# Attention over two-head pairs: one ring of three PSUM banks for maxima, tables and turned maxima; values moved behind scores and maxima

**Profiler page.** How to read it: one execution, slowest core, us unless ns; L and a number is a source line. 1 busy time by engine, 2 the same in 40 slices (tenths; PEclk the granted TensorE clock), 3 DMA queues, 4 the chain that set the end, 5 groups by cost and what they waited for, 6 DMA issues and landing times.

```text
span 789.1 us, 13804 instructions; the slowest of 8 cores (781.0 to 789.1 us)
## 1 busy us (share of the span) xinstructions
PE 674.4 (85%) x4720; PEld 289.9 (37%) x4720; DVE 603.7 (77%) x1660; ACT 455.0 (58%) x591; POOL 292.3 (37%) x364
## 2 busy tenths in 40 slices
PE   2367587875879899999999999999999999999876
PEld 1134345452522433333333333333333333334454
DVE  3676879777476878878878878878878878882795
ACT  3635455442513466667667667667667667657543
POOL 2325343443732333334334334434424424211532
PEclk9779989796955999999999999999999999999988
DMA  7301001103597778678679687688678687600011
GB/s 210 106 4 54 1 27 65 47 31 94 153 277 201 208 218 226 174 218 230 168 227 227 175 221 214 187 224 226 170 228 216 175 233 210 165 1 1 1 54 53
DMA packets 100906, 116.78 MB, mean 148 GB/s; under 512 B 8736, under 2 KB 94052, under 8 KB 100836
## 3 DMA queue, kind: packets, MB, share of 16 engines
q1 hardware_dynamic: 100836, 115.90, 53.4%
HBM read 69.42 MB, written 46.40 MB: 147 GB/s over the span
## 4 chain that ended last, share of the span: by engine, by line
PE 60%; DVE 23%; ACT 6%; issue 5%; POOL 4%; DMA 1%; DVEq 0%; ACTq 0%; POOLq 0%
PE o_bank L1420 16%; PE mx_bank L1358 12%; PE st L1369 10%; PE st L1381 7%; DVE parts L1285 5%; PE st L126 4%; PE tab_bank L1399 3%; DVE late L191 2%; DVE biased L1282 2%; DVE res L336 2%; ACT late L278 1%; PE tab_bank L1406 1%; POOL late L287 1%; PE st L200 1%; ACT early L1208 1%
## 5 line engine op out<-in xcount | busy, mean ns | idle before, releaser
L1228 ACT ACTIVATE late<-st 128x1024 f32<-128x1024 f32 x256 | 262.4, 1027 | 154.2 <-PE st L1381 154.2
L1285 DVE TENSOR_REDUCE parts<-mx_bank 128x1 f32<-128x512 f32 (+3 forms) x512 | 248.9, 502 | 16.8 <-PE mx_bank L1358 13.4
L1358 PE MATMUL mx_bank<-early 55*128 55x512 f16 (+3 forms) x704 | 194.8, 333 | 12.4 <-DVE parts L1285 8.1
L1190 POOL TENSOR_TENSOR early<-early 128x256 f32<-128x256 f32 x128 | 78.8, 615 | 286.0 <-ACT early L1208 283.8
L1381 PE MATMUL st<-early 55*128 55x384 f16 (+3 forms) x896 | 184.1, 290 | 0.0
L1420 PE MATMUL o_bank<-late,early 128*32 128x512 f32 x1024 | 136.4, 605 | 0.1
L1282 DVE CUSTOM_DVE_ANT_0 biased<-mx_bank,early 128x256 bf16<-128x256 f32 (+2 forms) x220 | 98.4, 447 | 45.8 <-PE mx_bank L1358 44.1
L1193 POOL TENSOR_TENSOR early<-early 128x256 f32<-128x256 f32 x128 | 94.2, 736 | 10.0
L1381 PEld LDWEIGHTS st<-early 55*128 55x128 f16 x896 | 51.3, 94 | 112.3 <-issue 112.2
L1369 PE MATMUL st<-ident,early 128*128 128x128 f32 x484 | 90.4, 291 | 2.6 <-ACT late L1228 2.0
L1358 PEld LDWEIGHTS mx_bank<-early 55*128 55x128 f16 x704 | 50.9, 94 | 110.7 <-DVE parts L1285 65.0
(11 more groups left out here) (168 smaller groups left out, 838.6 us busy)
## 6 DMA issues: line engine op xcount, KB each, us to landing
early<-scr_tab SPq DMA_DIRECT2D x88, 384.0 KB, 4.7
scr_tab<-early SPq DMA_DIRECT2D x128, 256.0 KB, 3.5
late<-scr_tab SPq DMA_DIRECT2D x40, 384.0 KB, 5.1
early<-scr_k SPq DMA_DIRECT2D x96, 64.0 KB, 3.9
scr_v<-late SPq DMA_DIRECT2D x4, 1024.0 KB, 4.9
early<-scr_v SPq DMA_DIRECT2D x16, 256.0 KB, 4.2
early<-in_x SPq DMA_DIRECT2D x4, 512.0 KB, 5.6
scr_tab<-early SPq DMA_DIRECT2D x2, 1024.0 KB, 6.9
```

Source lines behind the costliest of these rows:

```text
L1190: pool.tensor_tensor(self.step[:], self.above[:].unsqueeze(1).to_broadcast([P, HP, P]), tail[:, :, P - 1:P].to_broadcast([P, HP, P]), ALU. ...
L1228: act.activation(self.pt[:, s % PTS, :], self.chip.st[s % 2][:], ACT.Exp).then_inc(self.exp_done, 1)
L1285: dve.tensor_reduce(dst[:, kh:kh + 1], cols(far), AX_X, ALU.max, negate=True).then_inc(self.mx_done, 1)
L1358: mm = pe.matmul(chip.mx_bank[hh][:, ca:cb], q[r0:r0 + ROWS, i * P:(i + 1) * P], k[r0:r0 + ROWS, v, j0 + ca:j0 + cb], start=(at == 0), sto ...
```

**Old kernel.**

| what | before |
|---|---|
| time, median of 3 (lowest to highest) | 790.41 us (787.84 to 791.51) |
| the profiled execution's own time | 790.87 us |
| its span (slowest core) | 789.1 us |
| spans of the eight cores | 781.0 to 789.1 us |
| TensorE matmul busy | 674.4 us, 85% |
| VectorE busy | 603.7 us, 77% |
| ScalarE busy | 455.0 us, 58% |
| GpSimd busy | 292.3 us, 37% |
| DMA engines, mean share from 440 to 500 us | 76% |
| TensorE clock granted, 220 to 260 us; 260 to 720 us | 0.58; 1.00 |

**Computes.**

```python
content = jnp.einsum('bhik,bhjk->bhij', q, k) / scale
offsets = jnp.clip(idx[None, :] - idx[:, None], -w, w) + w       # w = 128
rp = jnp.einsum('bhik,rk->bhir', q, Wr) + br
pos = jnp.take_along_axis(rp, jnp.broadcast_to(offsets, (b, h, s, s)), axis=-1)
attn = jax.nn.softmax(content + pos, axis=-1)
out = jnp.einsum('bhij,bhjk->bhik', attn, v)
...
x = x + _L0_attn_b_ref(_layernorm(x, axis=-1), ...)
```

**Change tried.** The bank of the tables and the two banks of the maxima become one ring: every product of maxima, every table and every set of turned maxima takes the next of the three banks, in the order in which TensorE issues them, and waits for the reader of the item three before. The first six tables of pair 0 alternate between the bank of the tables and that of the outputs, as before; the tables of pair 1 did so before and are in the ring now. TensorE issues a step's table ahead of its windows; the products with the values stand mostly at the end of a step, behind scores and maxima, and no longer between the two halves of them. ScalarE copies the outputs of the pass before in step 1 (before: 2), takes the table ahead of the exponential in every step, TensorE turns the outputs at the end of step 2 (before: in 3), and VectorE normalises them in step 2 (before: 4). The queries of pair 1 are loaded in step 8 of pass -2 instead of ahead of it, and the values of each pair in step 11 instead of 3.

```diff
 
-    @staticmethod
-    def values_at(s):
-
-        return {1: [(-1, NTI - 1)], 5: [(0, 0)], 6: [(0, 1)], 8: [(0, 2)], 10: [(0, 3)], 12: [(0, 4)], 14: [(0, 5)],
-                15: [(0, 6)]}.get(s, [])
-
-    def table_bank(self, p, i):
-
-        return self.chip.o_bank if p < 2 and i % 2 == 0 else self.chip.tab_bank
-
-    @staticmethod
-    def tables_before(p, i):
-
-        return p * NTI + i - (1 if p < 2 and i > 0 else 0)
+    VALUES = {(4, 1): (0, 0), (6, 3): (0, 1), (8, 3): (0, 2), (10, 3): (0, 3), (12, 3): (0, 4), (14, 2): (0, 5),
+              (15, 3): (0, 6), (0, 3): (-1, NTI - 1)}
+
+    def plan_banks(self):
+
+        self.at = {}
+        for n in range(-2, self.chip.npairs + 1):
+            for s in range(STEPS):
+                p, w = self.max_of(n, s)
+                if n == -2 and p != 0:
+                    continue
+                if s in self.TURNS and self.on(n + 1):
+                    self.at["row", n + 1, self.TURNS.index(s)] = len(self.at)
+                if s % HP == 1 and self.on(n + 2):
+                    self.at["table", n + 2, s // HP] = len(self.at)
+                if self.on(p):
+                    for hh in range(HP):
+                        self.at["max", p * STEPS + w, hh] = len(self.at)
+        self.order = list(self.at)
+
+    def bank_of(self, *item):
+
+        chip = self.chip
+        if item not in self.at:
+            return (chip.o_bank, chip.tab_bank)[item[2] % 2]
+        return (chip.tab_bank, *chip.mx_bank)[self.at[item] % 3]
+
+    def wait_bank(self, pe, *item):
+
+        if item not in self.at:
+            wait_pos(pe, self.tab_taken, item[2] - 1)
+            return
+        k = self.at[item]
+        if k == 0:
+            pe.wait_ge(self.tab_taken, item[2])
+        if k < 3:
+            return
+        kind, a, b = self.order[k - 3]
+        if kind == "max":
+            pe.wait_ge(self.mx_done, a * HP + b + 1)
+        elif kind == "table":
+            pe.wait_ge(self.tab_taken, a * NTI + b + 1)
+        else:
+            pe.wait_ge(self.mrow_set, a * 2 + b + 1)
...
@@ -1137,8 +1168,9 @@
             sp.wait_ge(chip.x1_done, chip.nu * 2)
             chip.stored(sp, 1)
             load_q(0)
-            load_q(1)
         for s in range(STEPS):
+            if s == 8 and n == -2:
+                load_q(1)
             if s == 0 and n > -2 and self.on(n + 3):
                 if (n + 3) % NPR == 0:
                     chip.stored(sp, (n + 3) // NPR + 1)
@@ -1147,6 +1179,7 @@
             if s == 3 and self.on(n + 2):
                 wait_pos(sp, self.st_ready, n * STEPS)
                 load_k(n + 2)
+            if s == 11 and self.on(n + 2):
                 wait_pos(sp, self.av_done, n * NTI)
...
@@ -1205,29 +1238,25 @@
             act.wait_ge(self.tab_ready, p * NTI + c + 1)
             d, written = self.slot_written(p, c)
             wait_pos(act, self.tab_written[d], written)
-            act.activation(self.tab[c % TGS][:].rearrange("p h r -> p (h r)"), self.table_bank(p, c)[:], ACT.Identity)\
+            act.activation(self.tab[c % TGS][:].rearrange("p h r -> p (h r)"), self.bank_of("table", p, c)[:], ACT.Identity)\
                .then_inc(self.tab_taken, 1)
 
         if n == 0:
 
             act.wait_ge(self.chip.ffn.x_done, self.chip.nu)
         for s in range(STEPS):
-            if s == 2 and self.on(n - 1):
+            if s == 1 and self.on(n - 1):
                 act.wait_ge(self.av_done, n * NTI)
                 act.activation(self.os[:], self.chip.o_bank[:], ACT.Identity).then_inc(self.o_copied, 1)
             if n < 0 and s == SELECT_AT:
                 self.act_select(act, n + NSL)
-            table_here = s % HP == 1 and self.on(n + 2)
-            turned = s - 1 in self.TURNS
-            if table_here and not turned:
+            if s % HP == 1 and self.on(n + 2):
                 take_table(n + 2, s // HP)
             if self.on(n):
                 act.wait_ge(self.st_ready, n * STEPS + s + 1)
 
                 wait_pos(act, self.av_done, n * NTI + (s - PTS) // 2 + 1)
                 act.activation(self.pt[:, s % PTS, :], self.chip.st[s % 2][:], ACT.Exp).then_inc(self.exp_done, 1)
-            if table_here and turned:
-                take_table(n + 2, s // HP)
             yield
...
@@ -1270,14 +1299,16 @@
             near = near_tiles(i, kh)
             far = [j for j in range(kh * NT, (kh + 1) * NT) if j not in near]
             dst = self.parts[i // NT][:, hh, i % NT, :]
+            bank = self.bank_of("max", p * STEPS + w, hh)
 
             def cols(js):
-                return chip.mx_bank[hh][:, (js[0] - kh * NT) * P:(js[-1] + 1 - kh * NT) * P]
+                return bank[:, (js[0] - kh * NT) * P:(js[-1] + 1 - kh * NT) * P]
 
             if kh == 0 and hh == 0:
                 dve.wait_ge(self.win_loaded[i], self.loaded(p + 1))
             dve.wait_ge(self.mx_ready, (p * STEPS + w) * HP + hh + 1)
             if near:
+                wait_pos(dve, self.mx_done, (p * STEPS + w - 1) * HP + hh + 1)
                 b0 = (near[0] - i + 1) * P
...
@@ -1294,7 +1325,7 @@
         def set_mrow(p, h):
             dve.wait_ge(self.mrow_ready, p * 2 + h + 1)
             row = self.qs[p % NQ][:, h * CH:(h + 1) * CH]
-            dve.tensor_tensor(row, chip.tab_bank[:], row, ALU.add).then_inc(self.mrow_set, 1)
+            dve.tensor_tensor(row, self.bank_of("row", p, h)[:], row, ALU.add).then_inc(self.mrow_set, 1)
 
         def normalise(p):
             dve.wait_ge(self.out_ready, p + 1)
@@ -1315,9 +1346,7 @@
             if self.on(p):
                 for hh in range(HP):
                     reduce_maxima(p, w, hh)
-                    if s == 4 and hh == 0 and self.on(n - 1):
-                        normalise(n - 1)
-            elif s == 4 and self.on(n - 1):
+            if s == 2 and self.on(n - 1):
                 normalise(n - 1)
             if self.on(p):
...
@@ -1350,12 +1379,13 @@
             q, k = qs[p % NQ], ks[p % NSL]
             if w == 0 and hh == 0:
                 pe.wait_ge(self.k_loaded[p % NSL], (p // NSL + 1) * 6 * 16)
-            wait_pos(pe, self.mx_done, (p * STEPS + w - 1) * HP + hh + 1)
+            self.wait_bank(pe, "max", p * STEPS + w, hh)
+            bank = self.bank_of("max", p * STEPS + w, hh)
             cut = min(max(i + 1 - kh * NT, 0), NT)
             r0, j0 = hh * HB, kh * NT * P
             runs = [(v, ta * P, tb * P) for v, ta, tb in ((LEFT, 0, cut), (RIGHT, cut, NT)) if ta < tb]
             for at, (v, ca, cb) in enumerate(runs):
-                mm = pe.matmul(chip.mx_bank[hh][:, ca:cb], q[r0:r0 + ROWS, i * P:(i + 1) * P],
+                mm = pe.matmul(bank[:, ca:cb], q[r0:r0 + ROWS, i * P:(i + 1) * P],
                                k[r0:r0 + ROWS, v, j0 + ca:j0 + cb], start=(at == 0), stop=True, skip_group_check=True)
...
@@ -1395,15 +1425,16 @@
 
             if i == 0:
                 pe.wait_ge(self.q_loaded[p % NQ], (p // NQ + 1) * 6 * 16)
-            wait_pos(pe, self.tab_taken, self.tables_before(p, i))
-            pe.matmul(self.table_bank(p, i)[:], qs[p % NQ][:, i * P:(i + 1) * P], self.wt[:], start=True, stop=True)\
+            self.wait_bank(pe, "table", p, i)
+            pe.matmul(self.bank_of("table", p, i)[:], qs[p % NQ][:, i * P:(i + 1) * P], self.wt[:], start=True, stop=True)\
               .then_inc(self.tab_ready, 1)
 
-        def turn_maxima(p, h, tables):
+        def turn_maxima(p, h):
             pe.wait_ge(self.mneg_done, p * 2 + h + 1)
-            pe.wait_ge(self.tab_taken, tables)
+            self.wait_bank(pe, "row", p, h)
+            bank = self.bank_of("row", p, h)
             for t in range(NT):
-                mm = pe.matmul(chip.tab_bank[:, t * P:(t + 1) * P], self.mneg[h][:, t, :], chip.ident_h[:],
+                mm = pe.matmul(bank[:, t * P:(t + 1) * P], self.mneg[h][:, t, :], chip.ident_h[:],
                                start=True, stop=True, skip_group_check=True)
...
@@ -1432,33 +1463,39 @@
                     mm = pe.transpose(chip.o_bank[:, to * P:(to + 1) * P], self.os[:, src * P:(src + 1) * P], chip.ident[:])
             mm.then_inc(self.out_ready, 1)
 
+        def values_here(s, place):
+            if (s, place) in self.VALUES:
+                d, jt = self.VALUES[s, place]
+                if self.on(n + d):
+                    values(n + d, jt)
+
         if n == 0:
             self.pe_before_scores(pe)
         for s in range(STEPS):
             p, w = self.max_of(n, s)
-            turn = s in self.TURNS and self.on(n + 1)
-            if turn:
-                turn_maxima(n + 1, self.TURNS.index(s), min(n + 2, chip.npairs) * NTI + (s // HP if self.on(n + 2) else 0))
+            if s in self.TURNS and self.on(n + 1):
+                turn_maxima(n + 1, self.TURNS.index(s))
+            if s % HP == 1 and self.on(n + 2):
+                table(n + 2, s // HP)
             if self.on(n):
                 if s == 0:
```

(26 more changed lines are left out.)

**Predicted.** TensorE was taken to set the pace. Gains of 1.7 and 0.4 us less 0.8 us gave a net 1.3 us a pass, 18 us over 14 full passes: 772 us, range 761 to 786.

**Outcome.** The kernel now needs 4.0% less time.

| | before | after |
|---|---|---|
| time, median (lowest to highest) | 789.33 us (787.84 to 791.51) | 758.27 us (756.37 to 758.62) |
| ratio, 95% interval | | 0.9598 (0.9578 to 0.9617) |
| span of the profiled core | 789.1 us | 756.8 us |
| first exponential to that of pass 15 | 444.4 us | 414.8 us |
| one pass in the middle (passes 4 to 11) | 29.79 us | 27.83 us |

The kernel is 31 us faster, 4.0%. By the starts of ScalarE's exponentials in the two traces (16 a pass), passes 0 to 14 give 29.6 us, the last one 5.1, the first exponential comes 1.5 us sooner (262.1 for 263.6), and the end takes 4.1 us longer: 29.6 + 5.1 + 1.5 - 4.1 = 32.1, and the spans differ by 32.3. The median of the kernel before is of four runs here, and of three ahead of the prediction.

What follows compares the result with a forecast made beforehand.

Steps and rivals of the forecast that it cites:

- its busy share hides stops: In the passes, TensorE's busy time grants 0.84 us idle a pass but hides short stops, 0.21 us about eight times.
- Nothing is computed less: Over the whole kernel, the change removes no computation; no size was given.
- The third bank's 1.7 us: In every second step, without a table, a third bank changes a 0.21 us stop, about eight times a pass: 1.7 us.
- The 0.4 us of the turned maxima: Once a pass, turned maxima no longer wait behind the table copy in the same bank, 0.60 us on the chain; credited 0.4.
- The 0.8 us taken back: In steps 1 to 3, without values, VectorE has maxima and normalisation and is waited for: 0.8 us a pass lost.
- The loads counted as zero: The prologue's moved loads were taken to be worth zero.
- The strongest way to the other side: Maxima and tables share banks, so late table copies (0.60 us) stop maxima in prologue and 16 passes: 800 us; slower 0.09.

**Why the prediction was wrong.**

Forecast was 772 us, 761 to 786: faster by 18 us, from waits for PSUM banks alone. It came to 758.27 us, 31 us faster, below the range.

- **What sets the pace.** That TensorE paces the passes held, and that its busy share hides stops held too: it rose only from 58.32 to 59.22 of 60 us while the pass fell from 29.79 to 27.83 us. Of the pass before, 2.5 us were waits, counted as what stands above the shortest interval that any run shows between the starts of products of the same kinds; the busy share leaves 0.84.
- **The step that failed: the order of work was taken as costing and giving nothing but time for VectorE.** The sum held waits only, and of the change said "Nothing is computed less". The main cause of the measured outcome is that the ring and the order need each other: the ring with the order of work of before gave a pass of 28.91 us (774.97 us in all), the new order on three fixed banks 29.84 us, which is nothing in the full passes (784.74 us in all, by the last pass), both together 27.83 where the kernel before took 29.79. With the ring in place the order is thus worth 1.08 us a pass, and the ring in the old order 0.88.
- **What the order does.** It makes TensorE's own sequence cheaper: in the old order a pass changed 50 times between products on half the array's rows, products on all rows and the narrow value products, after 41 times, and a follower of another kind starts about 0.1 us later (0.32 us after a pair instead of 0.22; 0.31 after a table instead of 0.23). Changing the tiling mode drains TensorE, says the Trainium skill, "TensorEngine Tiling (Array Packing)", section "Key Properties", and these intervals agree. The shortest intervals between products of the same kinds, added up over a pass, come to 27.30 us in the old order and 26.05 in the new: 1.25 us less, or 1.08 with kinds told apart more coarsely. With VectorE's reductions and ScalarE's exponentials cut down, and the ring in both, the old order took 27.98 us a pass and the new one 26.34: 1.64 apart, of which some 0.4 by this count were waits.
- **What the order does to the waits.** With the ring it moves them. Scores that are finished ahead of the values let ScalarE start sooner: halving the exponential, with VectorE's reductions cut already, shortened the old order by 0.87 us a pass, the new one by 0.43. But with the ring and all the work, the waits come to 1.61 us a pass in the old order, 0.40 of it ahead of maxima, and 1.78 in the new, 1.53 of it ahead of maxima. By this count, which is an estimate, the cheaper sequence is the whole of the 1.08 us.
- **Why the order gives nothing without the ring.** The cheaper sequence brings the maxima closer together, and on fixed banks they wait for VectorE: by the same count TensorE lost 3.59 us a pass ahead of maxima with the order alone, 1.53 with the ring as well, and 1.71 before the change.
- **The third bank's 1.7 us.** The waits ahead of maxima did come to 1.71 us a pass, but by luck: the prediction took eight times 0.21 us, a maximum that follows four windows after 0.70 us against a table that does so after 0.49. With lighter reductions and exponentials a maximum follows four windows after 0.59 us, so 0.10 of the 0.21 is the dearer follower, and 1.2 of the 1.71 us stood between the two maxima of a step, not behind the windows. The ring in the old order took 1.31 of the 1.71 away and got 0.43 back as other waits, so it gave 0.88: behind VectorE stood ScalarE. Lightening VectorE's reductions there moved the pass by only 0.06 us.
- **The 0.4 us of the turned maxima** came, but not from their own bank being shared no longer. With the ring in the old order they waited for a table copy as before, 0.45 us a pass by starts; with the new order 0.10, on the ring and on fixed banks alike.
- **The 0.8 us taken back** was meant for the steps without values, which VectorE should hold up. VectorE does still hold the new pass up: lighter reductions shorten it by 1.06 us, to 26.77. But of the 1.53 us of waits ahead of maxima only 0.3 lie in steps 1 to 3 (0.2 before the change), so this term was oversized.
- **The last pass was left out of the sum** and gave 5.1 us (26.96 to 21.83). In nine of its 16 steps values or turned outputs used to part the scores of the two heads; now these run side by side in the two halves of the array, 0.32 us a step instead of 0.64, which is 2.9 us. Another 1.2 us are shorter waits for ScalarE, and 1.0 is a value product that only moved behind the last exponential.
- **The loads counted as zero** was right: with them at their old places the change took 758.14 us.
- **The strongest way to the other side**, late table copies stopping the maxima in the shared banks (800 us), did not come about: the pass fell by 1.94 to 1.96 us on every core.

**What to carry to other kernels.**

Where a matmul engine is "busy" nearly all the time, compare starts: the interval from one product to the next, by kind of follower, prices each order of work before anything is built. Keep products that use the array in the same way next to each other, and those that fill only half of it in pairs, also in the last round, where the usual partner is gone. Here a cheaper sequence paid only once the buffers behind it were deep enough for the tighter spacing, and the deeper buffers paid fully only once the next engine in line got its work early: cost such parts together, not one by one.

**What the runs showed of the hardware that was not expected.**

The end of the kernel became longer on some cores: from the last exponential on it takes 54.6 to 54.8 us on five of them and 58.2 on cores 3, 4 and 7, where before it took 54.1 to 54.9 on all. The work is the same, the granted clock of TensorE is not. Busy time of each engine on core 1 and on core 4 of the kernel after, same columns as above:

```profile
735.00:757.00 22.00, 10.08 (x78) 7.38 (x76) 9.42 (x10) 5.31 (x9) 3.23 (x2) 0.84 0.14 48
```

```profile
735.00:757.00 22.00, 13.22 (x77) 9.00 (x76) 9.50 (x10) 5.41 (x9) 3.23 (x2) 0.73 0.14 48
```

At a mean of 0.84 and 0.73 of 2.4 GHz, parts of this stretch ran at the lower level of 1.2 GHz, more of it on core 4: 13.22 us of products for 10.08. TensorE had been busy 6.77 of 10 us on both from 725 to 735 us. As the time is that of the slowest core, about 3 us of the gain went there; what decides it between cores that do the same work stays open.
